# Two pipeline ramps of a two-layer decoder kernel: keys stored by parts, K and V projected into PSUM banks of their own, one mixture batch combined tile by tile

**Profile.** How to read it: one execution, slowest core, us unless ns; L and a number is a source line. 1 busy time by engine, 2 the same in 40 slices (tenths; PEclk the granted TensorE clock), 3 DMA queues, 4 the chain that set the end, 5 groups by cost and what they waited for, 6 DMA issues and landing times.

```text
span 737.7 us, 15131 instructions
## 1 busy us (share of the span) xinstructions
PE 590.9 (80%) x5392; PEld 412.9 (56%) x5392; DVE 496.7 (67%) x1751; ACT 328.4 (45%) x698; POOL 198.6 (27%) x249
## 2 busy tenths in 40 slices
PE   4789989999999876659997146899999995258992
PEld 1556655555555544549996023566555543137992
DVE  3757899998987657864424247777989942664444
ACT  2156656666776642204443013466656661004430
POOL 6111111112221234066640765211101010024411
PEclk9999999999999988959999557999999995557997
DMA  4545454423332361017861154333333021002300
GB/s 108 126 119 140 124 132 96 110 65 80 92 91 44 115 188 29 0 35 194 244 166 40 46 121 116 88 88 89 88 88 80 11 89 29 0 16 55 105 30 28
DMA packets 66988, 64.68 MB, mean 88 GB/s; under 512 B 8073, under 2 KB 60994, under 8 KB 64322
## 3 DMA queue, kind: packets, MB, share of 16 engines
q1 hardware_dynamic: 63986, 57.68, 30.0%
q0 software_dynamic: 2928, 6.04, 3.7%
HBM read 51.14 MB, written 12.06 MB: 86 GB/s over the span
## 4 chain that ended last, share of the span: by engine, by line
PE 45%; DVE 22%; issue 11%; DMA 10%; POOL 5%; ACT 4%; SPq 2%; POOLq 0%; DVEq 0%; ACTq 0%
PE ps L745 6%; PE ps L766 5%; PE ps L723 5%; DVE ps L1410 4%; DMA slot_y_dram<-y_rows 4%; PE ps L752 3%; PE ps L958 3%; DMA stackK<-k_parts_dram 3%; PE ps L1070 2%; DMA stackQ<-mT 2%; POOL arena L2092 2%; PE ps L1044 2%; PE ps L972 2%; PE ps L1033 2%; PE ps L778 2%
## 5 line engine op out<-in xcount | busy, mean ns | idle before, releaser
L1182 ACT ACTIVATE arena<-ps 128x512 f32<-128x512 f32 (+1 forms) x320 | 173.3, 553 | 80.3 <-PE ps L752 67.7
L1414 DVE TENSOR_REDUCE mx<-ps 128x2 f32<-128x256 f32 (+1 forms) x192 | 109.7, 596 | 31.2 <-PE ps L729 25.3
L723 PE MATMUL ps<-stackK,stackQ 73*128 73x256 bf16 (+1 forms) x640 | 119.0, 272 | 13.7 <-DMA stackK<-k_parts_dram 9.9
L745 PE MATMUL ps<-stackQ,stackK 76*128 76x256 bf16 (+1 forms) x640 | 118.9, 268 | 7.1 <-DMA stackQ<-mT 7.1
L1410 DVE CUSTOM_DVE_ANT_0 ps<-ps,given 128x256 f32<-128x256 f32 x256 | 100.9, 450 | 4.2 <-PE ps L723 3.7
L766 PE MATMUL ps<-arena,v_aug 128*32 128x256 f32 (+1 forms) x1280 | 95.8, 373 | 1.9 <-ACT arena L1182 1.1
L723 PEld LDWEIGHTS ps<-stackK,stackQ 73*128 73x128 bf16 x640 | 63.7, 102 | 42.4 <-DMA stackK<-k_parts_dram 10.8
L745 PEld LDWEIGHTS ps<-stackQ,stackK 76*128 76x128 bf16 x640 | 50.5, 99 | 65.2 <-issue 26.6
L2066 POOL TENSOR_TENSOR rstd<-var_eps,neg_half 128x2 f32<-128x2 f32 x36 | 25.5, 707 | 199.7 <-DVE var_eps L1471 199.7
L2077 POOL DMA_INDIRECT slot_rows<-x_dram,tok x40 | 44.9, 1122 | 42.8 <-DVE tok L1682 32.5
L752 PE MATMUL ps<-givenT,ident_b 128*128 128x512 bf16 x128 | 49.2, 384 | 0.0
(11 more groups left out here) (299 smaller groups left out, 1116.2 us busy)
## 6 DMA issues: line engine op xcount, KB each, us to landing
stackQ<-q_parts_dram SPq DMA_DIRECT2D x54, 192.0 KB
stackK<-k_parts_dram SPq DMA_DIRECT2D x18, 576.0 KB
q_parts_dram<-q_parts SPq DMA_DIRECT2D x60, 64.0 KB
k_parts_dram<-k_parts SPq DMA_DIRECT2D x20, 192.0 KB, 2.1
slot_y_dram<-y_rows SPq DMA_DIRECT2D x32, 80.0 KB
wg_b<-in_L_ffn_wg SPq DMA_DIRECT2D x8, 256.0 KB, 3.7
wu_b<-in_L_ffn_wu SPq DMA_DIRECT2D x8, 256.0 KB, 4.4
wd_b<-in_L_ffn_wd SPq DMA_DIRECT2D x8, 256.0 KB, 5.0
```

What stands on the lines that cost most here:

```text
L723: mm = pe.matmul(psM[:, at % 3, j * S:j * S + kw], stackQ[0:KEY_ROWS, buf, h, qb * P:(qb + 1) * P], stackK[0:KEY_ROWS, buf, h, 0:kw], star ...
L745: mm = pe.matmul(psE[:, at % 3, i * S + q0:(i + 1) * S], stackK[:, buf, h, kb * P:(kb + 1) * P], stackQ[0:ALL_ROWS, buf, h, q0:S], start=n ...
L1182: act.activation(probsT[:, unit % 3, i:i + 2, q0:S], psE[:, at % 3, :].rearrange("p (h q) -> p h q", h=2)[:, :, q0:S], ACT.Exp, scale=SCAL ...
L1414: mm = dve.tensor_reduce(mx[:, qb, h:h + 2], psM[:, at % 3, :].rearrange("p (h k) -> p h k", h=2)[:, :, 0:kw], AX, ALU.max, negate=True)
```

**Timings so far.**

| | before |
|---|---|
| time, median of 3 runs | 741.07 us (738.08 to 742.5) |
| the profiled execution | 739.45 us, span 737.7 us |
| granted TensorE clock, mean | 0.892 |
| PE busy | 590.9 us, 80% |
| DVE busy | 496.7 us, 67% |
| ACT busy | 328.4 us, 45% |
| POOL busy | 198.6 us, 27% |
| chain that ended last | PE 45%, DVE 22%, issue 11%, DMA 10%, POOL 5% |
| PE line 723 (scores), idle before it | 13.7 us, of it 9.9 us behind the K stack's load |

**Computes.**

```python
# x is (4, 256, 128); 16 heads of width 8; ln = layernorm
x = ln(x + L0_attn(x))                   # causal                                steps 0-3
x = ln(x + L0_xattn(x, ctx))             # inside: self attention with a mask    steps 4-7,
                                         # cross attention                       steps 8-11, then relu FFN
x = ln(x + L0_moe(x))                    # 32 experts, top 4, capacity 160, plus a shared expert
x = ln(x + L1_attn(x))                   # window of 128                         steps 12-15
x = ln(x + L1_xattn(x, ctx, ctx))        # cross attention                       steps 16-19
x = ln(x + L1_moe(x))                    # 8 experts choose 256 tokens each
# attention: softmax(q @ k.T * 8**-0.5 + mask) @ v @ Wo + bo
# L0_moe: out[t] = shared(x[t]) + sum over k < 4 of gate[t, k] * y[slot[t, k]]
```

**Modification.** For steps 0 and 12 the K parts are stored one by one as each becomes ready, in three transfers of 64 KB instead of one of 192 KB. All three are still issued ahead of the loads of the stacks. The semaphore counts on the K stores follow. For the first two steps of each segment K is projected into bank 3 and V into bank 4, which the exponentials use only from a segment's first full iteration on, and the two matmul groups no longer wait for the reads of Q and K of the same step, only for those of the step before. Batch 0 of the first mixture is combined tile by tile: VectorE waits for the rows of tile 0 alone, adds its four choices, and then does tile 1. Before, it waited for both tiles.

```diff
@@ -266,6 +266,7 @@
         psX = ps[:, 7, :].rearrange("p (a q) -> p a q", a=2)
         psW = ps[:, 2:6, :].rearrange("p (a b) n -> p a (b n)", a=2)
         psA, psB = psX[:, 0, :], psX[:, 1, :]
+        psK, psV = ps[:, 3, 0:S], ps[:, 4, 0:S]
 
         pos_ps = ps[:, 7, :][:, 0:NT * E0].rearrange("p (t e) -> p t e", t=NT)
         rs_ps = ps[:, 7, :][:, 0:NT * (G0 + E0)].rearrange("p (t e) -> p t e", t=NT)
@@ -422,6 +423,14 @@
 
             return sum(NPART + 1 + (sends_mask(j) and not in_halves(j)) for j in range(n % 3, n + 1, 3))
 
+        def k_stores_until(n):
+
+            return sum(NPART if in_halves(j) else 1 for j in range(n + 1))
+
+        def in_ramp(n):
+
+            return n - (SEGMENTS[0][0] if n < SEGMENTS[0][1] else SEGMENTS[1][0]) < 2
+
         def in_halves(n):
 
             return n in (SEGMENTS[0][0], SEGMENTS[1][0])
@@ -538,10 +547,16 @@
             def store_parts(n):
 
                 par = n % 2
-                for c, ready in enumerate((q_hi, q_mid, q_split)):
+                q_ready, k_ready = (q_hi, q_mid, q_split), (k_hi, k_mid, k_split)
+                for c, ready in enumerate(q_ready):
                     sp.wait_ge(ready, n + 1)
                     sp.dma_start(q_parts_dram[par, :, c, :].rearrange("d (h t) -> d h t", h=NH), q_parts[:, par, c, :])\
                         .then_inc(q_stored, 16)
+                if in_halves(n):
+                    for c, ready in enumerate(k_ready):
+                        sp.wait_ge(ready, n + 1)
+                        sp.dma_start(k_parts_dram[par, c], k_parts[:, par, c, :]).then_inc(k_stored, 16)
+                    return
                 sp.wait_ge(k_split, n + 1)
                 sp.dma_start(k_parts_dram[par].rearrange("s p t -> p s t"), k_parts[:, par, :, :]).then_inc(k_stored, 16)
 
@@ -575,7 +590,7 @@
                 for o in range(NPART):
                     sp.dma_start(stackQ[o * rows:(o + 1) * rows, buf, heads, :],
                                  q_parts_dram[par, :, :, cols].rearrange("d s n -> (d s) n")).then_inc(loaded, 16)
-                sp.wait_ge(k_stored, 16 * (n + 1))
+                sp.wait_ge(k_stored, 16 * k_stores_until(n))
                 sp.dma_start(stackK[0:NPART * rows, buf, heads, :],
                              k_parts_dram[par].rearrange("b p t -> (b p t)").rearrange("(r o n) -> r o n", r=rows, o=1)
                              [:, :, cols].broadcast_to([rows, NPART, cols.stop - cols.start])).then_inc(loaded, 16)
@@ -690,13 +705,19 @@
                 return ctxT[:, n % B, :] if CROSS[n // B] else xT[:, n % 2, :]
 
             def project_k(n):
-                pe.wait_ge(q_resid, n + 1)
-                pe.matmul(psA, Wk[:, n // B, :], source(n), start=True, stop=True).then_inc(k_done, 1)
+                if not in_ramp(n):
+                    pe.wait_ge(q_resid, n + 1)
+                elif n != lo_of(n):
+                    pe.wait_ge(k_resid, n)
+                pe.matmul(psK if in_ramp(n) else psA, Wk[:, n // B, :], source(n), start=True, stop=True).then_inc(k_done, 1)
 
             def project_v(n):
-                pe.wait_ge(k_resid, n + 1)
+                if not in_ramp(n):
+                    pe.wait_ge(k_resid, n + 1)
+                elif n != lo_of(n):
+                    pe.wait_ge(v_ready, n)
                 for t in range(QB):
-                    mm = pe.matmul(psB[:, t * P:(t + 1) * P], source(n)[:, t * P:(t + 1) * P], Wv[:, n // B, :],
+                    mm = pe.matmul((psV if in_ramp(n) else psB)[:, t * P:(t + 1) * P], source(n)[:, t * P:(t + 1) * P], Wv[:, n // B, :],
                                    start=True, stop=True)
                 mm.then_inc(v_done, 1)
 
@@ -1156,13 +1177,13 @@
 
                 act.wait_ge(k_masked, n - 2 * B + 1)
                 if n >= 2:
-                    act.wait_ge(k_stored, 16 * (n - 1))
+                    act.wait_ge(k_stored, 16 * k_stores_until(n - 2))
                 act.activation(k_parts[:, n % 2, 0, :], k_rest[:, n % 2, :], ACT.Copy).then_inc(k_hi, 1)
 
-            def high_part(n, done, parts, ps, bias, stored, per_step, ready):
+            def high_part(n, done, parts, ps, bias, stored, stores, ready):
                 act.wait_ge(done, n + 1)
                 if n >= 2:
-                    act.wait_ge(stored, per_step * (n - 1))
+                    act.wait_ge(stored, 16 * stores)
                 if n // B == 0:
                     mm = act.activation(parts[:, n % 2, 0, :], ps, ACT.Copy)
                 else:
@@ -1318,14 +1339,14 @@
                         if j == stage_slot(PROJ_Q, i) and early:
                             if n % B == 0:
                                 act.wait_ge(w_loaded[n // B], 16 * W_LOADS[n // B])
-                            high_part(n, q_done, q_parts, psB, bqk[:, n // B, 0:1], q_stored, 16 * NPART, q_hi)
+                            high_part(n, q_done, q_parts, psB, bqk[:, n // B, 0:1], q_stored, NPART * (n - 1), q_hi)
                         if j == stage_slot(PROJ_Q + 1, i) and early:
                             middle_part(n, q_resid, q_parts, q_rest, q_mid)
                         if j == stage_slot(PROJ_K, i) and early:
                             if KIND[n // B] == KEYS:
                                 high_part_of_keys(n)
                             else:
-                                high_part(n, k_done, k_parts, psA, bqk[:, n // B, 1:2], k_stored, 16, k_hi)
+                                high_part(n, k_done, k_parts, psK if in_ramp(n) else psA, bqk[:, n // B, 1:2], k_stored, k_stores_until(n - 2), k_hi)
                         if j == stage_slot(PROJ_K + 1, i) and early:
                             middle_part(n, k_resid, k_parts, k_rest, k_mid)
                         ff = ff_batch(i, lo)
@@ -1393,7 +1414,7 @@
                 if n >= 3:
                     dve.wait_ge(pv_done, 8 * (n - 2))
                 dst = v_aug[:, n % 3, :, :, 0:DH]
-                src = psB.rearrange("p (t h d) -> p t h d", t=QB, d=DH)
+                src = (psV if in_ramp(n) else psB).rearrange("p (t h d) -> p t h d", t=QB, d=DH)
                 if n // B == 0:
                     dve.tensor_copy(dst, src).then_inc(v_ready, 1)
                 else:
@@ -1754,13 +1775,14 @@
 
                 tiles = range(QB * b, QB * (b + 1))
                 dve.wait_ge(sh_read, 2)
-                for t in tiles:
-                    dve.wait_ge(gathered[t], 16 * K0)
-                for k in range(K0):
-                    for t in tiles:
-                        mm = dve.scalar_tensor_tensor(Y[:, t, :], y_chosen[b][:, (t - QB * b) * K0 + k, :],
-                                                      gate[:, t, k:k + 1], Y[:, t, :], ALU.mult, ALU.add)
-                    link(mm)
+                for ts in ([t] for t in tiles) if b == 0 else (tiles,):
+                    for t in ts:
+                        dve.wait_ge(gathered[t], 16 * K0)
+                    for k in range(K0):
+                        for t in ts:
+                            mm = dve.scalar_tensor_tensor(Y[:, t, :], y_chosen[b][:, (t - QB * b) * K0 + k, :],
+                                                          gate[:, t, k:k + 1], Y[:, t, :], ALU.mult, ALU.add)
+                        link(mm)
                 xs = slice(QB * b, QB * (b + 1))
                 link(dve.tensor_tensor(Y[:, xs, :], Y[:, xs, :], X[:, xs, :], ALU.add))
                 norm_moments(Y[:, xs, :], b % 2, ("mixed", b))
@@ -1920,7 +1942,7 @@
                             if KIND[n // B] == KEYS:
                                 mask_keys(n)
                             else:
-                                rest(n, k_hi, k_parts, k_rest, psA, bqk[:, n // B, 1:2], k_resid, k_split)
+                                rest(n, k_hi, k_parts, k_rest, psK if in_ramp(n) else psA, bqk[:, n // B, 1:2], k_resid, k_split)
                         if j == stage_slot(PROJ_V, i) and early:
                             take_v(n)
                         if j == ADD_RESIDUAL and tail:
```

**After the run.** The kernel needs nearly the same time, 0.37% less.

| | before | after |
|---|---|---|
| time, median of 20 runs | 741.15 us (737.89 to 745.13) | 738.6 us (732.85 to 747.4) |
| ratio to before, 95% interval | | 0.9963 (0.9945 to 0.9982) |
| the profiled execution | 739.45 us, span 737.7 us | 737.56 us, span 735.8 us |
| granted TensorE clock, mean | 0.892 | 0.877 |
| PE busy | 590.9 us | 589.7 us |

A forecast was written before the change was run, and what follows sets the result against it. Two serial stretches, 8 to 21 and 415 to 437 us, were taken to bound the change, each ending with the K stack's load for the first scores. 0.6 + 1.1 + 0.3 = 2.0 us off 741.07 gives 739.1 us, range 736.4 to 741.8.

The forecast's parts named there:

- Step 12: Second ramp: combine by tiles and K's matmuls without their wait send the last store out 1.1 us earlier.
- the root: Before step 12, on GpSimd: it stands behind twelve gathers, so the combine by tiles is worth only 0.5 us.
- the low part: K's last part at step 12: without the 1.19 us wait it comes some 0.85 us earlier, given ScalarE's order.
- The stores: SyncE at step 12: three K stores to issue in place of one give back 0.3 us.
- The start: Step 0: K's matmuls lose a 1.07 us wait, the last store goes out at 12.65, not 13.27 us; gain 0.6 us.
- The way to the other side: K stacks' loads 1 us longer each, maxima's send longer, TensorE's full clock later: 743 us; slower by over 0.5%: 0.09.
- Step 13: Step 13's projections lose two short waits among the scores of the second ramp: 0.3 us.

**Why the prediction came near, and which of its steps failed.**

**What the gain is made of.** The change made the kernel 2.7 us faster (ratio 0.9963, 0.9945 to 0.9982). The main cause is the shorter path between the gathers of the first mixture's expert rows and the first scores of step 12, the first step of the second pipeline ramp; in the traces this path is 0.85 us shorter (33.50 to 32.65 us). That the gain sits there is shown by time. With the new PSUM banks and the combine by tiles at that place the kernel took 0.9963, 0.9974 (start left as before) and 0.9964 (keys stored in one transfer) of the time before. Without either there, with the start changed alone and with the keys stored by parts alone, it took 0.9993 and 1.0004. The single intervals overlap. Taken together, two kernels with both parts (the start left as before; one key store) have a mean of 739.2 us over 24 runs and the two without a mean of 741.7 us over 24 runs in the same sessions: 2.5 us, with an interval of 0.9 to 4.2 us. A fourth kernel with both parts, in which step 0's maxima are sent ahead of step 1's stacks, was slower than before (1.0036) for a reason at the start, given below. Of the two parts only one was run alone: the combine by tiles took 0.9986 (0.9956 to 1.0015) of the time before, so the time doesn't tell them apart.

The traces agree in direction. From the first gather, the K stack's load for step 12 is issued at 27.06, 27.06 and 26.93 us in the three traces with neither part there, and at 26.06, 26.34 and 26.20 us in those with both (25.43 with one key store). Behind the issue the traces overlap: the first scores come at 33.50, 32.36 and 33.15 us against 32.65, 32.73, 31.83 and 31.84, and the copy of step 12's turned outputs (nT) 0.9 us earlier on average (85.52 to 84.66). A single pair of traces would mislead: between step 0's matmuls of Q and the first gather the kernel after took 2.2 us more than before (398.14 against 395.97), and behind the first gather 4.3 us less (329.7 against 334.1).

**Step 12, forecast 1.1 us: right where the load is issued.** The prediction said that the K stack's load would go out 1.1 us earlier; it went out 1.00 us earlier after the first gather (27.06 to 26.06). Of this 0.56 us is GpSimd's inverse square root of the variance (the root), forecast at 0.5. VectorE had the variance 0.96 us earlier, but GpSimd, in program order, only reaches the root when its twelfth gather ends. With the combine by tiles alone the variance was ready at 418.93 and the root started at 419.67. The rest comes from K's matmuls, which no longer wait for the read of Q: GpSimd starts the low part 4.18 us after Q's matmuls instead of 5.16 (0.98 us, forecast 0.85), less the time of the stores.

**The stores, forecast to give back 0.3 us: right in kind, too small.** Three stores hold SyncE for 1.41 us, one for 0.39 to 0.41. With one store put back in the otherwise changed kernel the load is issued 0.50 us (start) and 0.62 us (step 12) earlier than with three. The stores by parts, with all else as before, moved the load by 0.1 to 0.2 us and left the time at a ratio of 1.0004. At the issue the banks brought the gain of a ramp, and the parts took about half of it away. The Trainium skill, "DMA: Bandwidth & Descriptors", section "Rules for kernel authors", says to coalesce many small transfers into one large; these rows agree, and the price seen here is the issue on SyncE. The half microsecond that one store wins back can't be seen in the time (0.9964 against 0.9963), where the intervals are about 2 us to either side.

**The start, forecast 0.6 us: this step failed.** The gain is there up to the first scores, 12.88 us after Q's matmuls instead of 13.41. The prediction then said that everything behind moves with it, and that the traffic moves along unchanged. Neither holds. The exponentials of step 0 start 25.55, 24.70 and 24.78 us after Q's in three traces with the start changed, and 24.99, 25.73, 25.04 and 25.31 us in the four without. The copy of step 1's turned outputs comes at 74.25, 74.56 and 73.80 us against 74.05, 74.90 and 73.79 (and 78.10 in a trace with a low spell of the clock). With the start changed alone the ratio was 0.9993. What takes the gain is the traffic of step 1: its stacks are issued ahead of the send of step 0's maxima, the 12 KB transfer that the exponentials wait for, and they moved too (its Q stacks go out 16.31 to 16.90 us after Q's matmuls with the start changed, 17.03 to 17.19 without). In the traces with the start changed the send was issued earlier and took 5.08 to 5.78 us; in those without it took 4.69 to 5.17 us. With the send put ahead of those stacks it took 2.67 us, but TensorE waited 6.59 us for step 1's K stack and the kernel was slower than before (1.0036, 1.0006 to 1.0066). So it is this traffic, and not the first scores alone, that sets the pace there. The way to the other side that the prediction named had three parts: the send did become longer at the start, but the K stacks' loads did not take 1 us more (5.21 to 5.15 us at step 0, 6.44 to 6.59 at step 12, from issue to scores). TensorE's rise to the full clock came only 0.5 us later: its bf16 matmuls of 128x256 turn from 0.42 to 0.27 us at 31.1 us after Q's before and at 31.7 after. The Trainium skill, "DMA: Bandwidth & Descriptors", section "Issuing engines are not separate DMA queues", says that all transfers run on the same 16 engines and interleave; the 12 KB send at 2.67 us ahead of the stacks and 4.69 to 5.78 us behind them agrees with that.

**Step 13, forecast 0.3 us: not told apart.** K's matmuls of step 13 run without their wait. From the first scores of step 12 to the copy of nT of step 12 it took 52.67 us before and 52.11 after, but 52.75 in the kernel with only the second ramp and the combine changed, so 0.3 us is within the scatter.

**What stays open.** The parts at step 12 that the traces bear out add up to 0.85 to 1.0 us. That is below the 2.0 us that was forecast and below the low end of the measured 1.3 to 4.1 us. So 739.1 us was near 738.6 us in part by luck: the sum was reached with a start term of 0.6 us that brought nothing the runs show, and the measured gain has a remainder that no term had. One candidate is a short low spell of the clock. Windows views of before and after, with TensorE's granted clock ahead of the DMA share:

```profile
530.00:550.00 20.00, 18.44 (x155) 10.82 (x154) 17.38 (x85) 11.90 (x25) 2.73 (x4) 0.91 0.30 74
```

```profile
530.00:550.00 20.00, 18.50 (x172) 11.21 (x171) 18.61 (x94) 12.96 (x26) 2.73 (x4) 1.00 0.38 89
```

Before, the clock falls to 1.2 GHz for about 3 us at 537.1 us, and steps 14 to 15 take 21.27 us from one copy of nT to the next, against 19.62 after. The spell was also there with the stores by parts alone and with the maxima sent first, and not with the start changed alone. TensorE had stood idle 1.49 us until 535.67 us, not long before the fall; the same 1.49 us are there with the combine by tiles alone, where the clock did not fall. The mean clocks of the single runs point the same way but show nothing for sure. With only the second ramp and the combine changed the mean granted clock was 0.8915 over 12 runs, against 0.8881 over the 35 runs of the kernel before in the same session. Within those 35, the runs at 0.883 or less took 743.7 us on average and those at 0.891 or more 739.8. Their mean clocks lie 0.010 apart, so by an estimate from these numbers the 0.0034 more in the changed kernel go with about 1.3 us. Whether the shorter ramp makes low spells rarer, and why, no run shows.

**What to carry to other kernels.**

In a pipelined start the first step's path isn't the whole path: look at which transfer ends last for the next step, and what a small urgent transfer has in front of it, before you count a gain at the first matmul as time. Splitting a store so that parts leave early pays only when its last part then leaves earlier; here each store cost about 0.47 us of SyncE, and what let the K stack's load go out earlier was freeing the projections by two unused PSUM banks. A change that is small beside the scatter between runs needs kernels with one part each, many runs of them, and a place in the trace where the gain should show. An input that is ready earlier brings nothing beyond the point at which the in-order engine that takes it (here GpSimd behind twelve gathers) gets there.

**What was not expected of the hardware.**

The K stack's load at the ramps, the same bytes issued in the same order, took very different times from issue to the first scores: 4.73 to 5.58 us in step 0 and 5.30 to 6.59 us in step 12 over the eight traces, with no tie to the change. Half a microsecond won at the issue can disappear in that.

With the projections of steps 0 and 1 back to back TensorE was granted 2.4 GHz for a short while at the start (V's projection took 0.99 us for step 1, and 1.06 us for step 0): its record falls back to 1.2 GHz at 19.0 us, after TensorE had stood idle from 15.80 us, and before the first scores at 20.80. So the scores ran at the low clock, with a mean granted clock of 0.51 from 20 to 40 us. The Trainium skill, "TensorE: Matmul & The Clock Gate", section "What's actually happening", says that the low clock is the default and activity lifts it; the trace agrees. The early rise was of no use: the scores' matmuls took as long as before (0.40 us for the first two).
